# Row maxima of the attention: products of high parts, in pairs on the two halves of TensorE's rows

**Trace summary.** How to read it: one execution, slowest core, us unless ns; L and a number is a source line. 1 busy time by engine, 2 the same in 40 slices (tenths; PEclk the granted TensorE clock), 3 DMA queues, 4 the chain that set the end, 5 groups by cost and what they waited for, 6 DMA issues and landing times.

```text
span 673.4 us, 12357 instructions
## 1 busy us (share of the span) xinstructions
PE 607.1 (90%) x4298; PEld 527.7 (78%) x4298; DVE 335.3 (50%) x880; ACT 276.0 (41%) x491; POOL 183.6 (27%) x235
## 2 busy tenths in 40 slices
PE   3786999999999999999999786999999949998992
PEld 2664888888888888888889575888887837897991
DVE  3545666666666666666513866221221488341112
ACT  2273455554545454544334422444443115442330
POOL 9526111011212121111300134111271021027772
PEclk9896999999999999999999987999999978999997
DMA  5231211122222222231001000112112020054983
GB/s 177 66 66 32 49 39 25 35 51 47 51 47 51 47 51 47 62 94 34 15 4 28 1 1 0 33 31 57 38 17 35 32 64 0 1 159 140 229 291 113
DMA packets 43089, 39.69 MB, mean 59 GB/s; under 512 B 10473, under 2 KB 34673, under 8 KB 43010
## 3 DMA queue, kind: packets, MB, share of 16 engines
q1 hardware_dynamic: 37236, 23.67, 12.3%
q0 software_dynamic: 5824, 15.64, 11.1%
HBM read 23.60 MB, written 3.16 MB: 40 GB/s over the span
## 4 chain that ended last, share of the span: by engine, by line
PE 79%; DVE 11%; POOL 3%; DMA 2%; ACT 2%; issue 2%; SPq 1%; POOLq 0%; DVEq 0%; ACTq 0%
PE bank L1324 19%; PE bank L1460 10%; PE bank L1284 6%; PE bank L1305 6%; PE bank L1227 5%; PE bank L1306 5%; PE bank L1229 4%; PE bank L1228 4%; PE bank L1631 3%; PE bank L1623 3%; PE bank L1602 2%; DVE ln L893 2%; POOL arena L707 2%; DVE stats L882 1%; PE bank L1286 1%
## 5 line engine op out<-in xcount | busy, mean ns | idle before, releaser
L1324 PE MATMUL bank<-arena 128*128 128x96 f32 x1152 | 144.9, 276 | 0.4 <-ACT arena L758 0.4
L758 ACT ACTIVATE arena<-bank 128x512 f32<-128x512 f32 x192 | 92.3, 491 | 128.6 <-PE bank L1308 88.2
L1324 PEld LDWEIGHTS bank<-arena 128*128 128x128 f32 x1152 | 140.6, 193 | 4.2 <-issue 0.5
L932 DVE TENSOR_REDUCE max_part<-bank 128x1 f32<-128x512 f32 (+3 forms) x128 | 73.6, 589 | 33.8 <-PE bank L1284 18.6
L1460 PE MATMUL bank<-w,arena 128*128 128x128 f32 (+1 forms) x576 | 79.4, 283 | 5.9 <-DVE arena L1107 5.3
L807 ACT ACTIVATE arena<-bank,b 128x512 f32<-128x512 f32 (+2 forms) x96 | 51.6, 546 | 73.5 <-PE bank L1229 73.5
L1460 PEld LDWEIGHTS bank<-w,arena 128*128 128x128 f32 (+1 forms) x576 | 70.7, 184 | 13.9 <-DVE arena L1107 5.9
L1284 PE MATMUL bank<-arena_r 128*128 128x512 f32 (+1 forms) x192 | 77.0, 412 | 3.8 <-DVE max_part L932 3.0
L1305 PE MATMUL bank<-arena_r 128*128 128x512 f32 x192 | 78.5, 409 | 1.8 <-DVE arena_r L944 1.4
L1107 DVE SCALAR_TENSOR_TENSOR arena<-bank,wsel_f,arena 128x128 f32<-128x128 f32 (+1 forms) x72 | 25.0, 349 | 90.2 <-PE bank L1460 89.8
L1306 PE MATMUL bank<-arena_r 128*128 128x512 f32 x192 | 67.2, 350 | 0.0
(11 more groups left out here) (227 smaller groups left out, 1093.8 us busy)
## 6 DMA issues: line engine op xcount, KB each, us to landing
arena<-in_w_g SPq DMA_DIRECT2D x34, 256.0 KB, 4.5
arena_r<-k_high_up POOLq DMA_DIRECT2D x32, 256.0 KB, 4.0
arena_r<-arena_r POOLq DMA_DIRECT2D x16, 256.0 KB, 2.9
w<-in_w_f SPq DMA_DIRECT2D x16, 256.0 KB, 2.9
w<-in_w_g SPq DMA_DIRECT2D x12, 256.0 KB, 3.6
arena<-z_rows SPq DMA_DIRECT2D x4, 256.0 KB, 3.6
inverse<-in_inverse SPq DMA_DIRECT2D x1, 896.0 KB
fwd_pair<-in_fwd_pair SPq DMA_DIRECT2D x1, 768.0 KB
```

The source lines that it names most:

```text
L758: act.activation(p_t[:, s_first[c]:s_first[c] + width], st[c % 2][:, before:before + width], ACT.Exp, scale=DK ** -0.5).then_inc(probs_rea ...
L932: dve.tensor_reduce(to, sm[m % 2][:, 0:width], AX.X, ALU.max, negate=True).then_inc(rows_used, 1)
L1324: mm = pe.matmul(pv[half][:, VW * (j % 4):VW * (j % 4 + 1)], p_t[:, at:at + P], v_head[b][:, i, :], start=(i == 0), stop=(i == j))
```

**Old kernel.**

| | before |
|---|---|
| time, median of 3 runs (range), us | 677.86 (675.15 to 679.23) |
| the profiled execution: time, span, us | 676.03, 673.4 |
| TensorE matmuls busy | 607.1 us, 90% |
| TensorE weight loads busy (beside the matmuls) | 527.7 us, 78% |
| VectorE busy | 335.3 us, 50% |
| ScalarE busy | 276.0 us, 41% |
| GpSimd busy | 183.6 us, 27% |
| mean granted TensorE clock | 0.958 |
| chain of waits that ended last, by engine | PE 79%, DVE 11% |

**Reference program.**

```python
qkv = x @ W_in + b_in
q, k, v = jnp.split(qkv, 3, axis=-1)
attn = jnp.einsum('bihd,bjhd->bijh', q, k) * scale
attn = attn * mask - NEG * (1.0 - mask)      # causal
attn = jax.nn.softmax(attn, axis=2)
res = jnp.einsum('bijh,bjhd->bihd', attn, v)
```

**Patch.** The row scores use the high parts alone, so that a product spans 64 partitions instead of 128. The two chunks of a pair are put on different halves: the first on partitions 0-63 (queries and `key_hl`), the second on partitions 64-127 (queries and `k_high_up`). Both go out after one wait, for both banks, at the place where the second chunk stood; their causal masks follow behind both products. The pass of the first head, ahead of the loop, keeps its form under a new name.

```diff
--- before.py
+++ after.py
@@ -1266,18 +1266,39 @@
                 x = slice(b * L + HALF * c, b * L + HALF * (c + 1))
                 product3(pj[c][:], (w_head_hi[:], w_head_lo[:]), (ln_hi[:, x], ln_lo[:, x])).then_inc(qk_done, 1)
 
-            def score_rows(hd, b, m, first=False):
+            def score_row_pair(hd, b, m):
 
                 n = hd * B + b
+                if m == 0:
+                    pe.wait_ge(k_low, n * 2 + 2)
+                    pe.wait_ge(q_moved, n * 16 + 16)
+                    pe.wait_ge(k_moved, n * 16 + 16)
+                    pe.wait_ge(max_row_ready, n)
+                else:
+                    pe.wait_ge(rows_used, n * NM + m)
+                for i in range(2):
+                    j, c, width = m_chunks[m + i]
+                    on_diag = P * j < HALF * c + width and P * j >= HALF * c
+                    rows, keys = slice(DK * i, DK * (i + 1)), (key_hl[b], k_high_up)[i]
+                    cols = max(width, FAST)
+                    mm = pe.matmul(sm[i][:, 0:cols], query_hh[b][rows, P * j:P * (j + 1)], keys[rows, HALF * c:HALF * c + cols], start=True, stop=not on_diag)
+                    if not on_diag:
+                        mm.then_inc(rows_done, 1)
+                for i in range(2):
+                    j, c, width = m_chunks[m + i]
+                    if P * j < HALF * c + width and P * j >= HALF * c:
+                        pe.matmul(sm[i][:, width - P:width], ident_b[:], mask_b[:], start=False, stop=True).then_inc(rows_done, 1)
+
+            def score_rows_first(m):
+
+                hd, b, n = 0, 0, 0
                 j, c, width = m_chunks[m]
                 if m == 0:
                     pe.wait_ge(k_low, n * 2 + 2)
                     pe.wait_ge(q_moved, n * 16 + 16)
                     pe.wait_ge(k_moved, n * 16 + 16)
-                if m == 0 and not first:
-                    pe.wait_ge(max_row_ready, n)
-                elif m >= 2 or not first:
-                    pe.wait_ge(rows_used, n * NM + m - 1)
+                if m >= 2:
+                    pe.wait_ge(rows_used, m - 1)
                 to = sm[m % 2]
                 on_diag = P * j < HALF * c + width and P * j >= HALF * c
                 cols = max(width, FAST)
@@ -1331,8 +1352,8 @@
                 final = last and b == 1
 
                 def rows(m):
-                    if not final:
-                        score_rows(hd + b, 1 - b, m)
+                    if not final and m % 2:
+                        score_row_pair(hd + b, 1 - b, m - 1)
 
                 scores(hd, b, 0)
                 scores(hd, b, 1)
@@ -1377,7 +1398,7 @@
                 project(0, 1, c)
             pe.wait_ge(v_ready, TB)
             for m in range(NM):
-                score_rows(0, 0, m, first=True)
+                score_rows_first(m)
                 if m < TB:
                     project_v(TB + m)
             pe.wait_ge(v_ready, NT)
```

**Effect.** New time over old: 1.0188, so slower.

| | before | after |
|---|---|---|
| time, median (range) of 4 runs, us | 676.68 (675.15 to 679.23) | 690.03 (686.96 to 691.66) |
| ratio, 95% interval | | 1.0188 (1.0137 to 1.0239) |
| the profiled execution: time, span, us | 676.03, 673.4 | 686.96, 684.8 |
| TensorE matmuls busy | 607.1 us | 611.9 us |
| VectorE busy | 335.3 us | 330.9 us |

A forecast was written before the change was run, and what follows sets the result against it. TensorE was taken to bound the attention loop (busy 219.26 of 220 us). Losing about 0.8 us and winning about 0.5 nets 0.3 us a head, 4.5 us over 15 passes, with lag about 7: 685 us, range 674 to 695.

The forecast's parts named there:

- A pair waits for both banks: Second half of a head in the attention loop: 5.4 us until the projection, before 4.60; loses about 0.8 us.
- two terms: Behind pair 8-9: its two reductions take about 1.3 us; pair 10-11 takes 0.1 to start and 0.35 for TensorE.
- The two halves of the array work at once: TensorE's paired row-score products in the loop: overlap thought likelier than running one after the other.
- A pair costs what its longer chunk costs, less a staggered start: Row-score pairs in the loop: 0.15 us saved per pair; a head's first half wins about 0.5 us.
- Net 0.3 us a head: Loss per loop pass if the halves overlap, 4.5 us over 15 passes.
- some more lag: Extra delay expected at each handover in the loop, bringing the expected loss to about 7 us.
- Strongest way to the other side: VectorE's handovers hide in the divide, six pairs save 0.9 us a head: 13 us, 665 us; faster by over 1% 0.13.
- the halves one after the other: Case where a pair's products in the loop don't overlap: about 0.9 us lost a head, 13 us over 15.
- the halves at once: Case where a pair's products in the loop overlap, thought likelier: 0.3 us lost a head, 4.5 us over 15.

**Why the prediction was right in direction and range, and short in size.**

The change sends the row-score chunks of the attention out in pairs, each product on half of TensorE's partitions, after one wait for both result banks. The kernel went from 676.68 to 690.03 us (ratio 1.0188, 1.0137 to 1.0239). Forecast were 685 us, a range of 674 to 695, and slower by over 1% as the likeliest of the three outcomes, at 0.47. The expected loss was 7 us; it is 13.4. Below, a head stands for one pass of the loop, over one head and batch: it took 18.19 us and takes 19.01.

**The main cause has two parts of similar size, both shown.** With full-height products put back and the pairs kept, the kernel took 682.95 us: the half-height products cost 7.1 us on top of the wait. With each reduction of a bank cut to 128 columns, so that TensorE hardly waits for VectorE, the changed kernel took 682.56 us: the wait for both banks costs 7.5 us on top of the height. With both taken out it took 675.18 us beside 675.84 of the kernel before, so that nothing else of the change costs time. By the periods of a head the steps add up: pairs at full height with short reductions -0.11 us, half height 0.49, the wait 0.44, together the 0.82 us that a head lost, 12.3 us over 15 heads.

- *A pair waits for both banks, so that TensorE's products and VectorE's reductions no longer overlap; from chunk 5's product (now the pair of chunks 4 and 5) to the projection it takes 5.4 us where it took 4.6.* Right in the sum: 5.45 us measured, and 5.43 with full-height pairs. The path was in part another, and that the sum came out so close is luck. Up to the pair of chunks 8 and 9 the forecast followed VectorE: reductions of chunks 6 and 7 done 3.06 us after the start, the pair 0.1 later. They were done after 3.12 and the pair started after 3.23; but with reductions cut to 128 columns it started after 3.23 as well, so TensorE's own work filled this time and VectorE held nothing up. Only the last pair waited. Behind pair 8-9 two terms missed and nearly cancelled: its reductions took 1.16 us for the 1.3 foreseen, and the last pair held TensorE for 0.48 us for the 0.35. Nor is all of the 0.85 us lost here waiting. With short reductions this part takes 4.83 us at full height and 5.01 at half: 0.23 us come with chunk 4, which moved in, and with pairing, 0.18 with the half height, and 0.44 with the wait.
- *The two halves of the array work at once.* Right: the products of a pair start within 0.01 us of each other.
- *A pair costs what its longer chunk costs, less a staggered start: 0.15 us saved per pair, and with chunk 4 gone, 0.5 us a head in the first part.* This is the step that failed. The first part of a head went from 6.34 to 6.28 us, a gain of 0.06. At full height the pairs bring it to 5.98, a gain of 0.36 for chunk 4's move and the pairing; half height, which was to save 0.3 more on the two pairs there, costs 0.30 instead (with it, the passage into the pair of chunks 4 and 5). With short reductions a half-height pair is on average 0.08 us dearer than its two chunks at full height (0.49 us a head over six pairs). The gain from overlap, one product less, is eaten by the passages: 0.12 us more from a mask to the first half-height product, 0.12 more from that to the next mask. The Trainium skill, page "TensorEngine Tiling (Array Packing)", section "Key Properties", says that changing the tiling mode drains TensorE, and that different tiles can execute in parallel. The traces agree as far as starts can show it: the products after a passage start 0.12 us late each way, and those of a pair start together. With single half-height chunks in the old places, each without a partner, a head took 3.37 us more than before and the kernel 734.95 us.
- *Net 0.3 us a head, with some more lag 7 us in all.* 0.82 us a head measured: 0.3, plus the 0.44 that the first part didn't give, plus 0.05 more in the second and a rounding. The lag that was added to reach 7 us had no row behind it.
- *Strongest way to the other side: a shorter VectorE chain and 0.15 us saved on all six pairs, 665 us.* Neither came. Even with VectorE out of the way the half-height pairs took 682.56 us.

The forecast compared the halves one after the other (13 us of loss) with the halves at once (4.5 us) and took the distance between them for the price of overlap. The halves do overlap, and the loss is still 13 us. The measured total looks as if there were no overlap; only the timeline and the kernel with full-height pairs tell the two apart.

The size of each part has some play. By the period of a head in the profiled executions (19.01 us with the change, 18.70 with full-height pairs) the height costs 0.31 us a head, 4.7 us in 15, against 7.1 by the medians; the profiled execution of the changed kernel, 686.96 us, is the fastest of its four runs. The ratios to the kernel before (1.0188 with the change, 1.0112 with full height, 1.0114 with short reductions) put each part at about 5 us on top of the other. So either is 5 to 8 us, and neither is nil. What makes a passage cost 0.12 us inside TensorE no run took apart; the traces only show that the weight load of the product behind a passage starts with the product, where it stands 0.24 us ahead between full-height score products and 0.04 ahead behind a mask. Several pairs under one passage, which would need more banks, weren't tried.

**What to carry to other kernels.**

Half-height products that run side by side pay for two passages each time they are mixed with full-height work: 0.24 us between masks and 0.28 between score products here, about one product of 512 columns (0.24). One pair at a time gains nothing even at full width (0.62 against 0.64 us, and a loss for narrower ones). So leave the height alone, or put several pairs between two passages; that the latter pays is an inference that no run here tested. And before two buffers are put under one wait, add up what their reader does between two such waits: where TensorE filled one bank while VectorE read the other, the joint wait puts the reader's time on the path. Here it did so at one pair of six, where TensorE's work in between was shorter than the reductions, and cost 0.44 us a head.

**What the runs showed of the hardware.**

- Two half-height products on different halves of the partitions start within 0.01 us of each other (182.59 and 182.60).
- Between products of 128 and 64 partitions, TensorE's next start comes 0.09 to 0.12 us late on the way in, and 0.12 (a mask follows) to 0.19 us (a product of 512 columns follows, 0.43 instead of 0.24) on the way out. The lost time doesn't appear as idle time of PE, since the modelled durations cover it: in the changed kernel with each reduction cut to 128 columns TensorE was busy in 220.00 of 220 us, and the kernel was 6.7 us slower than before. It shows only in the distances between starts.
- At a passage the weight load isn't ahead of its product: loads and products both start at 189.99 and 190.65 around a single half-height chunk, where between full-height score products the load starts 0.24 us ahead (181.11 and 181.35), and behind a mask 0.04 (180.52 and 180.56).
- A half-height product without a partner gains nothing: the score product behind it starts 0.43 us later, where behind a full-height one of the same 512 columns it starts 0.24 us later.
- With single half-height chunks the granted clock fell to 0.53 between 60 and 90 us, where the kernel before has 0.88, with PE busy 29.64 of 30 us; about 9 us of the first head's 33.45 go with it. The changed kernel has 0.92 there, and the other kernels with pairs 0.83 to 0.93. What in the single chunks goes with the lower level no run took apart.
